# Cross attention with exact maxima: rounds of four small products in place of three, and one bank for turned pieces

## The diff under test

The small products of the stage come in groups of four, to the three banks of `ps_s` and the second bank of `ps_t`. ScalarE copies the third and the fourth bank of each group to SBUF, each to a buffer of its own. The turned pieces have the first bank of `ps_t` alone. The 60 units make fifteen rounds in place of twenty; the two first chunks have 8 and 4 units of phase 1 among them in place of 6 and 6. The order of rounds and query products is set anew; the number of query products is the same. The later 36 units keep three banks.

```
-M_BANKS = 3
+M_BANKS, G_BANKS = 3, 4
-UNITS_EARLY = 6
+UNITS_EARLY = [8, 4, 0, 0]
-TRIPLES = {8: (AFTER_TURNED, AFTER_QUERIES), 9: (AFTER_PRODUCTS,), 10: (AFTER_TURNED,), 11: (AFTER_TURNED,), 12: (AFTER_TURNED,),
-           13: (AFTER_TURNED, AFTER_QUERIES), 14: (AFTER_PRODUCTS,), 15: (AFTER_TURNED,), 16: (AFTER_TURNED,), 17: (AFTER_TURNED,),
-           18: (AFTER_TURNED, AFTER_QUERIES), 19: (AFTER_PRODUCTS,), 20: (AFTER_TURNED,)}
+ROUNDS = {8: AFTER_TURNED, 9: AFTER_TURNED, 10: AFTER_TURNED, 11: AFTER_TURNED, 12: AFTER_PRODUCTS, 13: AFTER_TURNED,
+          14: AFTER_TURNED, 15: AFTER_TURNED, 17: AFTER_PRODUCTS, 18: AFTER_TURNED, 19: AFTER_TURNED, 20: AFTER_TURNED}
+UNIT_BANK = [u % (G_BANKS if u < PHASE0_UNITS else M_BANKS) for u in range(PHASES * UNITS)]
+UNIT_PREVIOUS = [max((w for w in range(u) if UNIT_BANK[w] == UNIT_BANK[u]), default=None) for u in range(PHASES * UNITS)]
-Q0_FILL = [0] * 6 + [6, 0, 4, 2, 1, 1, 1, 4, 4, 2, 2, 3, 4, 4, 1]
-Q0_FIRST = {8: 2, 13: 2, 18: 2}
-Q0_ENDS = (6, 12, 17)
-Q0_SPLIT, Q0_TURNED, Q0_TRIPLE = 9, 3, 5
+Q0_FILL = [0] * 6 + [4, 3, 3, 2, 2, 1, 3, 3, 3, 3, 3, 3, 3, 2, 1]
+Q0_AHEAD = (6,)
+Q0_SPLIT, Q0_TURNED, Q0_TRIPLE = 9, 3, 6
-MOVED_BANK = M_BANKS - 1
-MOVED = PHASE0_UNITS // M_BANKS
+MOVED_FROM = 2
+MOVED_ROUND = G_BANKS - MOVED_FROM
+MOVED = PHASE0_UNITS // G_BANKS * MOVED_ROUND
...
-        piece_bank = {piece: ps_t[:, n % 2, :] for n, piece in enumerate(PIECES)}
+        piece_bank = ps_t[:, 0, :]
+        unit_banks = [ps_s[:, 0, :], ps_s[:, 1, :], ps_s[:, 2, :], ps_t[:, 1, :]]
...
                 def piece_free(piece):
                     n = PIECES.index(piece)
-                    if n >= 2:
-                        kind, old = PIECES[n - 2]
+                    if n:
+                        kind, old = PIECES[n - 1]
...
                 def max_unit(u):
                     phase, q, ct, r, bank = unit(u)
-                    if M_BANKS <= u < PHASE0_UNITS + M_BANKS and u % M_BANKS == MOVED_BANK:
-                        pe.wait_ge(max_moved, b * MOVED + u // M_BANKS)
-                    elif u >= M_BANKS:
-                        pe.wait_ge(max_free, b * PHASES * UNITS + u - M_BANKS + 1)
+                    if u >= G_BANKS and is_moved(UNIT_PREVIOUS[u]):
+                        pe.wait_ge(max_moved, b * MOVED + moves(UNIT_PREVIOUS[u]))
+                    elif u >= G_BANKS:
+                        pe.wait_ge(max_free, b * PHASES * UNITS + UNIT_PREVIOUS[u] + 1)
...
-                def move_maximum(t):
-                    u = t * M_BANKS + MOVED_BANK
-                    act.wait_ge(max_full, b * PHASES * UNITS + u + 1)
-                    if t >= 2:
-                        act.wait_ge(max_free, b * PHASES * UNITS + u - 2 * M_BANKS + 1)
-                    nc.scalar.activation(moved[t % 2], unit(u)[-1], copy).then_inc(max_moved, 1)
+                def move_round(t):
+                    for n in range(MOVED_ROUND):
+                        u = t * G_BANKS + MOVED_FROM + n
+                        act.wait_ge(max_full, b * PHASES * UNITS + u + 1)
+                        if t:
+                            act.wait_ge(max_free, b * PHASES * UNITS + u - G_BANKS + 1)
+                        nc.scalar.activation(moved[n], unit(u)[-1], copy).then_inc(max_moved, 1)
```

More of the change, by code:

```diff
@@ L137, in unit_order @@
         early += [(0, q, ct, r) for ct, r in units]
-        n = UNITS_EARLY if q + 2 < CHUNKS else 0
+        n = UNITS_EARLY[q]
         early += [(1, q, ct, r) for ct, r in units[:n]]
@@ L428, in unit, with is_moved, moves @@
         def unit(u):
-            return (*UNIT_ORDER[u], ps_s[:, u % M_BANKS, :])
+            return (*UNIT_ORDER[u], unit_banks[UNIT_BANK[u]])
+        def is_moved(u):
+            return u < PHASE0_UNITS and u % G_BANKS >= MOVED_FROM
+        def moves(u):
+            return u // G_BANKS * MOVED_ROUND + u % G_BANKS - MOVED_FROM + 1
         @block.sync
@@ L628, in _ @@
                         pe.wait_ge(vw2_ready, 1)
-                        turn_x(0, 0, piece_bank[("x", 0)], gx_turned)
+                        turn_x(0, 0, piece_bank, gx_turned)
                     at, lo, hi = KR * n % KEYS, V_HEADS[n][0] * DH, (V_HEADS[n][-1] + 1) * DH
@@ L669, in turn_g @@
                     for t in range(ST):
-                        last = turned(piece_bank[("g", i)][:, t * P:(t + 1) * P], gst[:, t, :, :].rearrange("p h k -> p (h k)"))
+                        last = turned(piece_bank[:, t * P:(t + 1) * P], gst[:, t, :, :].rearrange("p h k -> p (h k)"))
                     last.then_inc(gt_full, 1)
@@ L719, in _, with a_round @@
                         piece_free(("x", m))
-                        turn_x(i % 2, kt, piece_bank[("x", m)], gx_turned)
-                    def triple(place):
+                        turn_x(i % 2, kt, piece_bank, gx_turned)
+                    def a_round(place):
                         nonlocal first
[L724 to L728, removed]
+                        if ROUNDS.get(m) == place:
+                            max_units(first, G_BANKS)
+                            first += G_BANKS
+                    ahead = Q0_FILL[m] if m in Q0_AHEAD else 0
                     queries0(done, ahead)
-                    triple(AFTER_TURNED)
+                    a_round(AFTER_TURNED)
                     if m >= 1:
@@ L735, in _ @@
                             turn_g(i - 1)
-                    triple(AFTER_PRODUCTS)
+                    a_round(AFTER_PRODUCTS)
                     queries0(done + ahead, Q0_FILL[m] - ahead)
                     done += Q0_FILL[m]
-                    triple(AFTER_QUERIES)
+                    a_round(AFTER_QUERIES)
                 queries0(done, Q0_SPLIT)
@@ L744, in _ @@
                 done += Q0_TURNED
-                for u in range(first, PHASE0_UNITS, M_BANKS):
-                    max_units(u, M_BANKS)
-                    if u + M_BANKS < PHASE0_UNITS:
+                for u in range(first, PHASE0_UNITS, G_BANKS):
+                    max_units(u, G_BANKS)
+                    if u + G_BANKS < PHASE0_UNITS:
                         queries0(done, Q0_TRIPLE)
@@ L1043, in copy_x @@
                             act.wait_ge(xt_stored[old % XT_RING], 16 * (b * XT_STORES[old % XT_RING] + XT_NTH[old]))
-                    nc.scalar.activation(xt[:, xt_slot(m), :], piece_bank[("x", m)], copy).then_inc(xt_copied, 1)
+                    nc.scalar.activation(xt[:, xt_slot(m), :], piece_bank, copy).then_inc(xt_copied, 1)
                 for m in range(VT_HALF - 1):
@@ L1060, in copy_g @@
                     act.wait_ge(gt_full, b * CHUNKS + i + 1)
-                    nc.scalar.activation(g[:, i * CHUNK:(i + 1) * CHUNK], piece_bank[("g", i)], copy).then_inc(g_ready, 1)
+                    nc.scalar.activation(g[:, i * CHUNK:(i + 1) * CHUNK], piece_bank, copy).then_inc(g_ready, 1)
                 def q0_highs(j):
@@ L1066, in q0_highs @@
                     nc.scalar.activation(qt_h[:, j, :], q0_banks[j], copy).then_inc(q0_high, 1)
-                def move_maximum(t):
-                    u = t * M_BANKS + MOVED_BANK
-                    act.wait_ge(max_full, b * PHASES * UNITS + u + 1)
-                    if t >= 2:
-                        act.wait_ge(max_free, b * PHASES * UNITS + u - 2 * M_BANKS + 1)
-                    nc.scalar.activation(moved[t % 2], unit(u)[-1], copy).then_inc(max_moved, 1)
-                triples = 0
+                def move_round(t):
[5 more added lines that the diff above has]
+                        nc.scalar.activation(moved[n], unit(u)[-1], copy).then_inc(max_moved, 1)
+                rounds = 0
                 def move_maxima(m, place):
[L1079 to L1082, removed]
+                    nonlocal rounds
+                    if ROUNDS.get(m) == place:
+                        move_round(rounds)
+                        rounds += 1
                 for k in range(2):
@@ L1107, in _ @@
                 copy_g(CHUNKS - 1)
-                for t in range(triples, MOVED):
-                    if t == MOVED - 2:
+                for t in range(rounds, PHASE0_UNITS // G_BANKS):
+                    if t == PHASE0_UNITS // G_BANKS - 1:
                         q0_highs(3)
-                    move_maximum(t)
+                    move_round(t)
                 q0_highs(4)
@@ L1363, in unit_maxima @@
                         a, q, ct, r, bank = unit(u)
-                        if u < PHASE0_UNITS and u % M_BANKS == MOVED_BANK:
-                            dve.wait_ge(max_moved, b * MOVED + u // M_BANKS + 1)
-                            bank = moved[u // M_BANKS % 2]
+                        if is_moved(u):
+                            dve.wait_ge(max_moved, b * MOVED + moves(u))
+                            bank = moved[u % G_BANKS - MOVED_FROM]
                         else:
@@ L1399, in _ @@
                 for i in range(1, CHUNKS):
-                    chunk = per_chunk + (UNITS_EARLY if i < CHUNKS - 1 else 0)
```

(5 more changed lines are left out.)

## The program it belongs to

```
hs     = mha(x @ Wq, enc @ Wk, enc @ Wv)          # rows of x attend to 150 keys
ca_q1  = einsum('btc,th->bch', ca, Wq_ca)[:, linspace rows]
ca_hs1 = mha(ca_q1, x, x)                         # attends to all 2048 rows of x
ca_hs2 = mha(ca_hs1 @ Wq, ca @ Wk_ca, ca @ Wv_ca)
out    = (hs + ca_hs2) @ Wout + b_out + x
```

## The kernel as it stood

| | |
|---|---|
| time, median of 3 runs | 1514.12 us (1513.77 to 1514.87) |
| profiled execution: its own time, its span | 1514.71 us, 1512.7 us |
| busy: PE, DVE, ACT | 1485.7 us (98%), 787.8 us (52%), 665.7 us (44%) |
| granted TensorE clock | 1.0 in every slice |
| second batch: first maximum of the stage, row maxima | 427.28 us, 472.98 us |
| busy in 426.7 to 474.0 us: DVE | 41.79 of 47.3 us |
| query products one behind the other, start to start | 0.23 us |
| starts of turned pieces with products between | 417.37, 418.64, 419.95 us |
| 421 to 476 us: weight loads for the small products waiting for VectorE's maxima | 4.0 us, 13 times |

### One profiled run, no edit

One profiled execution on the slowest core, in us unless ns is written; L12 is line 12 of the kernel. 1 busy time (PEld: TensorE's weight loads), 2 busy tenths in 40 slices (PEclk: granted clock), 3 DMA queues, 4 the chain that ended last, 5 costly groups with the idle time before them and its releaser, 6 DMA issues.

```text
span 1512.7 us, 24716 instructions
## 1 busy us (share of the span) xinstructions
PE 1485.7 (98%) x10310; PEld 1237.9 (82%) x10310; DVE 787.8 (52%) x1596; ACT 665.7 (44%) x1391; POOL 2.8 (0%) x12
## 2 busy tenths in 40 slices
PE   7999999999999999999999999999999999999998
PEld 5764799999985489999997449999998745999998
DVE  6785535344478363443448815435345873453533
ACT  2558623233266852333335783324234577332322
POOL 0000000000000000000000000000000000000000
PEclk9999999999999999999999999999999999999999
DMA  6640011120252001140035100213005500121101
GB/s 240 229 158 1 7 58 67 61 107 27 105 195 96 1 21 52 58 159 19 28 136 195 57 1 20 96 49 133 10 36 171 172 36 2 35 88 51 62 18 44
DMA packets 46681, 117.28 MB, mean 78 GB/s; under 512 B 3661, under 2 KB 5317, under 8 KB 45019
## 3 DMA queue, kind: packets, MB, share of 16 engines
q1 hardware_dynamic: 37036, 93.91, 17.9%
q10 hardware_dynamic: 9535, 21.80, 3.8%
HBM read 77.33 MB, written 39.17 MB: 77 GB/s over the span
## 4 chain that ended last, share of the span: by engine, by line
PE 93%; DVE 3%; ACT 1%; issue 1%; DMA 1%; SPq 0%
PE ps_w L524 47%; PE ps_s L524 18%; PE ps_t L524 16%; PE ps_t L534 7%; PE ps_w L534 4%; DVE unit_max L1370 2%; ACT work L1170 1%; PE ps_s L534 1%; DMA xc<-in_L_xattn_Wv_ca_dram 0%; DMA xc<-in_x_dram 0%; DVE ca_mat L1386 0%; DVE ot L1483 0%; ACT ot L1153 0%; DVE z_norm L1440 0%; DVE work L1494 0%
## 5 line engine op out<-in xcount | busy, mean ns | idle before, releaser
L524 PE MATMUL ps_w<-wo_h,ot 128*128 128x320 f32 x1280 | 310.4, 314 | 0.6 <-DVE ot L1483 0.6
L1140 ACT ACTIVATE work<-ps_s,neg_max 128x150 f32<-128x150 f32 x512 | 152.1, 402 | 223.4 <-DVE neg_max L1429 223.4
L524 PEld LDWEIGHTS ps_w<-wo_h,ot 128*128 128x128 f32 x1280 | 220.3, 188 | 0.9 <-DVE ot L1483 0.9
L1370 DVE TENSOR_REDUCE unit_max<-ps_s 128x1 f32<-128x512 f32 x304 | 193.2, 683 | 31.7 <-PE ps_s L524 28.4
L524 PE MATMUL ps_w<-wo_l,ot 128*128 128x320 f32 x640 | 197.6, 309 | 0.0
L524 PEld LDWEIGHTS ps_w<-v_all,work 120*128 120x128 f32 x1280 | 170.3, 191 | 3.1 <-issue 2.6
L524 PE MATMUL ps_w<-v_all,work 120*128 120x162 f32 (+1 forms) x1280 | 171.3, 288 | 0.0
L1425 DVE TENSOR_REDUCE neg_max<-ps_s 128x6 f32<-128x900 f32 x64 | 70.0, 1094 | 165.3 <-PE ps_s L524 165.3
L524 PE MATMUL ps_s<-keys_h,qt_h 128*128 128x300 f32 (+1 forms) x448 | 140.1, 313 | 0.0
L524 PE MATMUL ps_s<-keys_h,qt_l 128*128 128x300 f32 (+1 forms) x448 | 131.5, 294 | 0.0
L524 PE MATMUL ps_s<-keys_l,qt_h 128*128 128x300 f32 (+1 forms) x448 | 131.2, 293 | 0.0
(11 more groups left out here) (175 smaller groups left out, 2436.6 us busy)
## 6 DMA issues: line engine op xcount, KB each, us to landing
xc<-in_x_dram SPq DMA_DIRECT2D x32, 1280.0 KB, 6.5
out_dram<-work ACTq DMA_DIRECT2D x64, 320.0 KB, 2.2
xt_all<-work SPq DMA_DIRECT2D x60, 256.0 KB, 2.5
xt_l<-xt_all SPq DMA_DIRECT2D x12, 1280.0 KB, 5.6
y_all<-in_L_xattn_Wk_dram SPq DMA_DIRECT2D x4, 960.0 KB
y_all<-in_L_xattn_Wv_dram SPq DMA_DIRECT2D x4, 960.0 KB
pick<-pick_all SPq DMA_DIRECT2D x16, 194.0 KB
xc<-in_L_xattn_Wq_dram SPq DMA_DIRECT2D x1, 1600.0 KB, 10.6
```

What stands on the lines that cost most here:

```text
L524: return nc.tensor.matmul(out, lhs, rhs, start=start, stop=stop, skip_group_check=True)
L1140: return nc.scalar.activation(probs[:, h * KEYS:(h + 1) * KEYS], ps_s[:, bank, c * KEYS:(c + 1) * KEYS], exp, bias=neg_max[:, s % 2, h:h + ...
L1370: v.tensor_reduce(unit_max[:, a, n, q:q + 1], bank, AX_X, ALU.max).then_inc(max_free, 1)
```

## Expected

TensorE was taken to bound the stage, with VectorE close behind. Per batch 3.3 - 0.8 - 0.15 - 0.5 = 1.9 us, about 7.5 us in four, gave 1506.5 us, range 1501 to 1512, chance of faster 0.82.

## On the chip

New time over old: 0.9978, so close to no change.

The kernel after takes 1510.86 us (median of 13 runs, 1510.16 to 1511.64) against 1513.93 us for the kernel before on the same chip: ratio 0.9978, 95% interval 0.9971 to 0.9985, or 3.1 us less. The profiled execution took 1510.52 us, its span is 1508.7 us.

The account below looks back on a forecast made before the run.

Parts of the forecast that it names:

- The price of a round: Product stage of phase 0: a round costs TensorE 0.67 us in switching, so five fewer save 3.3 us per batch.
- The fourth product rides along: Rounds of small products: a fourth starts with the other three in its own bank, as four score-stage products do.
- The single bank costs little: Turned pieces: the next waits for ScalarE's 0.60 us copy, ended about 1.25 us after piece start; pieces come 1.3 us apart.
- VectorE's pace: Product stage: stalls of 0.4 us in two end gaps, 0.15 us before row maxima, 0.5 us at middle pieces, per batch.
- The way to slower: Turned pieces: ScalarE waits in a round's second copy; 0.2 us for each of 20 pieces, 1518 us; chance of slower 0.07.
- pieces 8 to 12: Mid-stage turned pieces: they carry twenty maxima in place of eighteen, where VectorE was already full; 0.5 us taken off.

## Afterwards

### Why the prediction was right in its direction and wrong in its size

The forecast was 7.5 us less, 1506.5 us in a range of 1501 to 1512; measured were 3.1 us less, 1510.86 us. The direction, the place and the mechanism held: TensorE sets the time of the stage of products, and it is shorter because there are fifteen groups (rounds) of small products in place of twenty. The size was wrong by more than half.

**The main cause of the measured outcome.** Five rounds fewer save TensorE 2.1 us in each batch (its steps, each at its undisturbed length, add up to 53.90 us in place of 56.02); 0.9 us of that is lost to waits from the single bank for turned pieces and the new order of rounds and query products, and 0.4 us more to VectorE, which leaves 0.8 us per batch, 3.2 us in four, where 3.1 us were measured. With VectorE's reductions halved in both kernels they took 1503.49 and 1508.54 us, 5.05 us apart, 1.2 us per batch: the 2.1 us less the 0.9 us for bank and order. With the full reductions 3.1 us are left, and the difference is VectorE's. The shares hold for this order of taking them off and do not simply add up: the kernel before without the products of five of its twenty rounds, so with the old order and two banks, is 2.7 us per batch shorter with halved reductions but only 1.1 to 1.2 us with full ones, wherever the clock held. There VectorE took 1.5 us more (part of it perhaps because that run makes six maxima ready at once); in the kernel after, the bank and the order had already slowed TensorE, and VectorE took only 0.4 us more.

**The price of a round: the step that failed most.** It was read as 0.67 us, from one place late in the stage, between two query products, and multiplied by five: 3.3 us per batch. There a round breaks a run of query products (one every 0.23 us), and both the step into it (0.32-0.33 us) and the steps out of it (0.46 and 0.34 us) are paid. Most rounds stand next to a turned piece or its products, where such steps are paid in any case; there a round costs 0.47 to 0.52 us. With the products of five of the twenty rounds left out, and VectorE's reductions halved, the kernel took 1497.59 us against 1508.54: 0.53 to 0.55 us per round. In the new order, where the neighbours of the other steps changed as well, the net by undisturbed steps is less again: (56.02 - 53.90) / 5 = 0.42 us. This term was 1.2 us per batch, 4.7 us in all, too high.

**The fourth product rides along: right.** With it left out and all else kept, the kernel took 1510.78 us, against 1510.86. In the trace four products to four banks start within 0.01 us. The Trainium skill says in "TensorEngine Tiling (Array Packing)", section "Gotcha 1: PSUM Pressure", that different row tiles write to different banks of PSUM. This kernel does so, four row groups to four banks; no run here puts two row groups into one. By this rule the fourth product needs a bank of its own, and it takes it from the turned pieces.

**The single bank costs little: wrong.** The sum set ScalarE's copy (0.60 us, ended about 1.25 us after the piece began) against a pace of 1.3 us and took what was left as enough. With both banks given back, in the new order and without the fourth product, the kernel took 1507.84 us, 2.94 us less than the same with one bank. The margin of 0.05 us does not last: early pieces come every 1.31 to 1.43 us, in place of 1.27 to 1.31, and after a turned split the next piece waits 0.17 us for the copy. The new order costs TensorE something as well, for which the forecast had no term: only four query products stand ahead of the products of the second chunk, where there were six, and VectorE's copy of the first chunk's results shows through with 0.40 us; this was read from the trace and not tried alone. With fifteen rounds in both and halved reductions, the kernel with four banks and the new order takes 1503.49 us and the one with the old order and two banks for the pieces 1497.59 us, 1.5 us per batch for bank and order together: the 0.9 us of waits, and 0.6 us by which the undisturbed steps save less in the new order than the 2.7 us that five rounds cost in the old one.

**VectorE's pace: the end of the stage right, the sum too high.** The forecast took off 1.45 us per batch for it: a stall of 0.4 us in each of the two gaps between the last three rounds, 0.15 us before the row maxima, 0.5 us in the middle. At the end VectorE does set the pace (2.39 us for four maxima), but the waits fall elsewhere. In the second batch the last three rounds start at 463.26, 465.28 and 467.29 us, 2.02 and 2.01 us apart, which is TensorE's own pace (2.05 us was forecast for it); only the last round waits 0.2 us, and the wait for the row maxima grew from 0.48 to 0.95 us, though twelve query products in place of nine stand ahead of it (the forecast counted two more, not three). At pieces 8 to 12 the wait is 0.2 us, at 437.50 us, less than the 0.3 us that the kernel before loses there; a wait of 0.43 us came at the last split instead. And VectorE held the kernel before back as well: halving its reductions brought 1.30 us per batch there and 1.69 us in the new one, so the change added only 0.39 us. The new waits were counted and the old ones that went away were not. That this error of 1.1 us offset most of the first was luck; without it the forecast would have been further off.

**The way to slower** (ScalarE sits in a round's second copy until VectorE frees the buffer, so that the turned pieces come late by 0.2 us each, 1518 us) did not happen: in the second batch of the kernel after, from 426 to 472 us, no idle time of ScalarE was ended by VectorE. Turned pieces are late through the single bank elsewhere, by up to 0.1 us each at 416 to 420 us, before any round, and around the turned splits, and the size is 0.6 to 0.7 us per batch in place of 4. Nor does 1518 us follow from the forecast's own terms: 1.9 less 4 us is 2.1 us per batch slower, 8.4 us in four, 1522.5 us.

### What to carry to other kernels

The price of a small piece of work on a full TensorE depends on its neighbours: read the step from start to start with it and without it, in each kind of place, and sum over the places, not from one place times the count. When waits for a second engine are taken off a gain, take the waits that it already causes off as well; halving that engine's work in both kernels gives both numbers. A buffer given up costs even where the schedule seems to leave a margin, if the margin is a few hundredths of a microsecond in every step.

### What the runs showed of the hardware

- A fourth product of 12 rows in a fourth row group, to a fourth bank, starts with the other three and costs nothing that can be measured: 1510.78 us without it, 1510.86 with it. The Trainium skill, "TensorE: Matmul & The Clock Gate", section "The mechanism", draws tiles in different row groups overlapping, each start about 4 ns after the last. The trace agrees within its 0.01 us.
- What a round of such small products costs TensorE depends on its neighbours. In a run of query products (128 rows, one every 0.23 us) the starts are 0.33 us apart into the round and 0.46 and 0.34 us out of it, 0.67 us more in all; beside turned pieces or their products it is 0.47 to 0.52 us.
- The granted clock of TensorE fell to half, from 2.4 to 1.2 GHz, for nearly 7 us, from 1177 us on, in the fourth batch of the kernel with the products of five rounds left out and full reductions. TensorE's record ahead of it is busy but for 0.04 us in the 2 us from 1174 us, with a round stretched by waiting for banks (1.04 us for the round at 1173.95 us that takes 0.50 undisturbed). It cost 3.1 us in the profiled run. The run of that kernel with the full clock took 1509.20 us and the ten with a mean of 0.995 to 0.998 took 1511.43 to 1514.86 us, so most of the spread goes with the clock. No other profiled kernel here shows it, and its cause is open.
